# VectorE's moments one block later in three node stages, and aggregates added by GpSimd in the third

## The edit

The lists below are indexed by stage. In stages 1 to 3 the moments of block b-1 now come behind the products of block b and ahead of its statistics; reciprocal and shift in stages 2 and 3 are taken two blocks behind, as in stage 4; the Newton steps of two blocks are spread over two steps, 4 in the even and 9 in the odd one. Lags of normalisation and store grow by one in stages 2 and 3; that of the square root stays. In stage 3 GpSimd adds the aggregates to the rows (`add_rows`), and TensorE's identity products are left to stage 2.

```diff
 RING = 8
 TRING = 4
 SQRT_LAG = [2, 2, 2, 3]
-APPLY_LAG = [4, 3, 3, 4]
-STORE_LAG = [5, 4, 4, 5]
+APPLY_LAG = [4, 4, 4, 4]
+JOINED = [0, 4, 0, 0]
+STORE_LAG = [5, 5, 5, 5]
 A_LEAD = [5, 2, 2, 2]
 QUAD = 4
 NRING = 8
...
 
         node_uses = [len(range(k, NBLK, NRING)) for k in range(NRING)]
 
+        def rows_added(l, b):
+            return b + NBLK * sum(not JOINED[m] for m in range(l))
+
         def node_slot(l, k, turn):
 
             return turn + (l * node_uses[k] + 1)
...
 
                 def aggregate_load(b, k):
                     at = b if isinstance(b, int) else sp.snap(b)
-                    if l in (0, 3):
-                        wait(sp, x_added, b + ({0: 1, 3: NBLK + 1}[l] - NRING) if not isinstance(b, int) or b >= NRING else 0)
+                    if JOINED[l] and (not isinstance(b, int) or b >= NRING):
+                        wait(sp, sc_ready, 2 * (b + (l * NBLK + 1 - NRING)))
                     elif not isinstance(b, int) or b >= NRING:
-                        wait(sp, sc_ready, 2 * (b + (l * NBLK + 1 - NRING)))
+                        wait(sp, x_added, b + (rows_added(l, 1) - NRING))
                     alone(sp, passed["sp"])
                     sp.dma_start(an[:, k].rearrange("p t c -> p (t c)"),
                                  arows[bass.ds(at, 1)].rearrange("o p c -> (o p) c")).then_inc(a_in[k], 16)
...
                     gp.tensor_tensor(x, x, row, ALU.add).then_inc(x_added, 1)
                     angle_steps(*((), (2,), (5,), ())[part])
 
+                def add_rows(b, k, turn):
+                    gp.wait_ge(a_in[k], node_slot(l, k, turn) * 16)
+                    gp.wait_ge(nturned, node_count(l, b))
+                    alone(gp, passed["gp"])
+                    x = xn[:, k].rearrange("p (t c) -> p t c", t=BT)
+                    gp.tensor_tensor(x, x, an[:, k, :, 2:AW], ALU.add).then_inc(x_added, 1)
+
                 def add_both(b, k, turn):
                     kk, tt = back(k, turn, 1, NRING)
                     ka, ta = back(k, turn, APPLY_LAG[3], NRING)
...
                         gp.tensor_tensor(x, x, an[:, k, :, 2:AW], ALU.add).then_inc(x_added, 1)
                     if within(b, 1, NBLK + 1):
                         gp.wait_ge(second_gated, b)
-                        gp.wait_ge(x_added, b + NBLK)
+                        gp.wait_ge(x_added, b + rows_added(l, 0))
                         alone(gp, passed["gp"])
                         x = xn[:, kk].rearrange("p (t c) -> p t c", t=BT)[:, 2:4]
                         gp.tensor_tensor(x, x, second[:, kk % XGR, 0:2], ALU.add).then_inc(first_added, 1)
...
                         bring_gates(b, k)
                     if l == 0:
                         gate_and_add(b, k, turn)
+                    if l == 2 and within(b, 0, NBLK):
+                        add_rows(b, k, turn)
                     if l == 1:
                         bring_marks(b, k, turn)
                     if l == 3:
...
                     mm = nc.tensor.matmul
                     if G == 1:
                         A, B = bank[4 + 2 * (kk % 2)], bank[5 if l == 0 else 5 + 2 * (kk % 2)]
-                        fresh = l == 0
+                        fresh = not JOINED[l]
 
                         def last_tile():
                             if not fresh:
...
                             mm(B[:, 0:F], turned_x[4], sc[l][:, 3 * F + S:4 * F + S], start=fresh, stop=False)
                             mm(B[:, 0:S], turned_x[3], sc[l][:, 3 * F:3 * F + S], start=False, stop=True).then_inc(sc_ready, 1)
 
-                        if fresh:
+                        if l == 0:
                             wait(pe, y_stt, base - 3)
                             alone(pe, passed["pe"])
                             last_tile()
...
                             o, e = c * CH, min((c + 1) * CH, 3 * F)
                             last = mm(A[:, o:e], turned_x[c], sc[l][:, o:e], start=fresh, stop=fresh or c == 3)
                         last.then_inc(sc_ready, 1)
-                        if not fresh:
+                        if l:
                             last_tile()
                     else:
                         two = lambda ap, n: ap.rearrange("p (g c) -> p g c", c=n)
...
                     k2 = k % 2
                     base = b * 2 + 2 * l * NBLK
                     kk, tt = back(k, turn, 1, NRING)
-                    ka = (k - 2) % NRING if k % 2 == 0 else 0
+                    odd = k % 2
+                    ka = (k - 2 - odd) % NRING
                     stt = nc.vector.scalar_tensor_tensor
 
                     v, a, c, found = (bank[7][:, 8 * n:8 * n + 8].rearrange("p (r t) -> p r t", r=2) for n in range(4))
...
                     ops.append(lambda: nc.vector.tensor_copy(R, found))
                     ops.append(lambda: stt(out=shift[:, ka:ka + 2, :], in0=mv[:, ka:ka + 2, :, 0], scalar=-1.0, in1=found,
                                            op0=ALU.mult, op1=ALU.mult))
-                    done = [0]
-                    rooted = l == 0 and k % 2 == 0 and within(b, 2, NBLK + 1)
+                    done = [QUAD if odd else 0]
+                    rooted = l == 0 and within(b, 2, NBLK + 2)
 
                     def root(n=1):
                         for _ in range(n):
                             i = done[0]
-                            if not rooted or i > ROOT_OPS:
+                            if not rooted or i > ROOT_OPS or i >= QUAD and not odd:
                                 return
                             if i == 0:
                                 dve.wait_ge(mv_ready, b)
                             else:
-                                dve.wait_ge(root_chain, (b - 2) * ROOT_OPS + 2 * i)
+                                dve.wait_ge(root_chain, (b - 2 - odd) * ROOT_OPS + 2 * i)
                             if i < ROOT_OPS:
                                 ops[i]().then_inc(root_chain, 2)
                             else:
                                 ops[i]().then_inc(shift_ready, 2)
                             done[0] += 1
 
-                    late = 2 if l == 3 else 1
+                    late = 2
                     ki, ti = back(k, turn, late, NRING)
 
                     def inverse():
...
                             dve.wait_ge(gates_ready, b + 1)
                         else:
                             dve.wait_ge(attr_copied, node_count(l, b))
-                        if l in (0, 3):
-                            dve.wait_ge(x_added, b + {0: 1, 3: NBLK + 1}[l])
+                        if not JOINED[l]:
+                            dve.wait_ge(x_added, b + rows_added(l, 1))
                         alone(dve, passed["dve"])
                         if l == 3:
                             dve.wait_ge(sc_ready, base + 1)
...
                                 last = stt(out=row, in0=ob[:, o:o + F], scalar=gate, in1=row, op0=ALU.mult, op1=ALU.add)
                                 if j == tiles[-1]:
                                     last.then_inc(y_stt, 1)
-                                root()
+                                if odd:
+                                    root()
 
                     def statistics(ks):
                         for j in range(BT):
...
                             last = nc.vector.bn_aggr(mv[:, ks, j, :], stats[:, ks % 2, j, :])
                             if j == BT - 1:
                                 last.then_inc(mv_ready, 1)
-                            root(2 if j == BT - 1 else 1)
+                            if odd:
+                                root()
 
                     if l == 3:
                         if within(b, 0, NBLK):
...
                             inverse()
                             negated_mean()
                         return
-                    if not within(b, 0, NBLK):
+                    if within(b, 0, NBLK):
+                        products()
+                    if within(b, 1, NBLK + 1):
+                        dve.wait_ge(stats_ready, node_count(l, b - 1))
+                        alone(dve, passed["dve"])
+                        moments(kk)
+                    if within(b, 0, NBLK):
+                        dve.wait_ge(y_stt, base + 2)
+                        dve.sem_inc(y_sum, 1)
+                        statistics(k)
+                    else:
                         root(ROOT_OPS + 1)
                         inverse()
                         negated_mean()
-                        return
-                    products()
-                    dve.wait_ge(y_stt, base + 2)
-                    dve.sem_inc(y_sum, 1)
-                    statistics(k)
-                    dve.wait_ge(stats_ready, node_count(l, b))
-                    alone(dve, passed["dve"])
-                    moments(k)
-
-                steps(dve, 0, NBLK + (2 if l == 3 else 1), NODE_STEADY, node_vectors, NRING)
+
+                steps(dve, 0, NBLK + 2, NODE_STEADY, node_vectors, NRING)
 
                 if l == 1:
```

(3 more changed lines are left out.)

## What the kernel has to compute

```python
# layer l, for every node; lin is a block-diagonal 160x160 product
y = x + gate_x * lin(x, W_sc) + gate_agg * aggregate   # layer 0: cos / sin of an angle as gates
x = (y - mean(y)) / sqrt(var(y) + 1e-5)                # layernorm over the 160 numbers
```

## Baseline

| | |
|---|---|
| median of 3 runs | 4779.89 us |
| profiled execution, own time | 4765.23 us |
| its span | 4763.2 us |
| TensorE, products | 3892.8 us busy (82%) |
| VectorE | 2716.4 us (57%) |
| ScalarE | 2204.5 us (46%) |
| GpSimd | 2488.6 us (52%) |
| mean granted TensorE clock | 0.898 of full speed |

### One profiled run, no edit

The page is one execution under the profiler, slowest core; times in us unless marked ns, Lnnn a source line. Parts: engine busy times, 40 slices in busy tenths (PEclk is TensorE's granted clock), DMA queues, the critical chain, the costliest instruction groups (busy, mean ns, idle before and its releaser), DMA issues.

```text
span 4763.2 us, 103759 instructions
## 1 busy us (share of the span) xinstructions
PE 3892.8 (82%) x26652; PEld 3544.0 (74%) x26652; DVE 2716.4 (57%) x10500; ACT 2204.5 (46%) x6014; POOL 2488.6 (52%) x2969
## 2 busy tenths in 40 slices
PE   1788888666588888889978998889988888887887
PEld 1677877665588888877767887777778888887776
DVE  2455555688644444468844444448865555555776
ACT  0222222466532323267733333347764444445777
POOL 1455555688655555466644554430014554456888
PEclk9788888888788888899978788889989999999999
DMA  7511111577511111178821111128851111114776
GB/s 300 206 44 43 42 40 38 172 254 253 168 44 44 42 40 39 29 239 291 288 57 40 44 42 39 37 88 298 297 184 42 41 40 39 37 33 142 241 241 210
DMA packets 424016, 572.42 MB, mean 120 GB/s; under 512 B 218602, under 2 KB 242154, under 8 KB 419594
## 3 DMA queue, kind: packets, MB, share of 16 engines
q1 hardware_dynamic: 280746, 289.68, 20.6%
q10 hardware_dynamic: 61488, 166.57, 9.0%
q0 software_dynamic: 81680, 114.98, 8.9%
HBM read 356.40 MB, written 233.79 MB: 124 GB/s over the span
## 4 chain that ended last, share of the span: by engine, by line
PE 51%; another core or an unknown queue 14%; ACT 11%; issue 10%; DVE 8%; DMA 3%; ACTq 1%; POOL 1%; DVEq 1%; SPq 1%; POOLq 0%
PE bank L797 10%; PE bank L764 9%; PE bank L812 3%; PE bank L807 3%; PE bank L873 3%; PE bank L817 3%; PE bank L771 3%; ACT arena L1042 3%; PE bank L876 3%; PE bank L789 2%; PE bank L820 2%; PE bank L885 2%; PE bank L754 2%; DVE stats L1372 2%
## 5 line engine op out<-in xcount | busy, mean ns | idle before, releaser
L551 POOL DMA_INDIRECT aggregates<-arena,meta x784 | 791.5, 1010 | 1141.3 <-ACT arena L961 340.7
L764 PE MATMUL bank<-same_all,msg 128*98 (+1 forms) x6272 | 856.6, 296 | 0.1
L764 PEld LDWEIGHTS bank<-same_all,msg 128*98 128x98 f32 x6272 | 815.7, 185 | 0.6 <-issue 0.6
L954 ACT ACTIVATE w<-bank 1x162 f32<-1x162 f32 (+1 forms) x784 | 256.3, 327 | 1157.5 <-PE bank L797 660.5
L538 POOL DMA_INDIRECT xg<-x_after,meta x588 | 584.2, 994 | 261.8 <-issue 256.9
L797 PE MATMUL bank<-w,arena 98*128 98x32 f32 (+1 forms) x4704 | 696.0, 288 | 0.0
L1042 ACT ACTIVATE arena<-arena,shift,rstd 128x160 f32<-128x160 f32 x1500 | 658.3, 513 | 61.1 <-DVE shift L1307 58.5
L797 PEld LDWEIGHTS bank<-w,arena 98*128 98x128 f32 x4704 | 663.5, 213 | 0.0
L1218 DVE COPY arena<-bank 98x512 f32<-98x512 f32 x392 | 269.7, 688 | 546.0 <-remote 287.9
L1260 DVE TENSOR_TENSOR arena<-bank,yv 128x192 f32<-128x192 f32 x294 | 105.0, 357 | 720.9 <-PE bank L817 364.8
L1372 DVE BATCH_NORM_STATS2 stats<-arena 128x6 f32<-128x160 f32 x1600 | 454.7, 313 | 43.2 <-DVE arena L1365 8.6
(11 more groups left out here) (155 smaller groups left out, 7600.7 us busy)
## 6 DMA issues: line engine op xcount, KB each, us to landing
arena<-aggregates SPq DMA_DIRECT2D x400, 324.0 KB
x_after<-arena ACTq DMA_DIRECT2D x300, 320.0 KB
arena<-x_after SPq DMA_DIRECT2D x300, 320.0 KB
aggregates<-arena ACTq DMA_DIRECT2D x25, 1296.0 KB, 11.8
arena<-nodes SPq DMA_DIRECT2D x100, 320.0 KB
out<-arena ACTq DMA_DIRECT2D x100, 320.0 KB
same_all<-sorted_dst SPq DMA_DIRECT2D x7, 1792.0 KB, 6.4
aggregates<-arena,meta POOLq DMA_INDIRECT x784
```

What stands on the lines that cost most here:

```text
L551: gp.indirect_dma_start(agg, at, tot[:, kk % TRING, t, 0:AW], None, bounds_check=NP - 1, oob_is_err=False).then_inc(spread[kk], 16)
L764: last = nc.tensor.matmul(bank[5 + t][0:MR, c * P:(c + 1) * P], msg[:, k2, t, c, :], same_all[:, bass.ds(here[t], P)], start=True, stop=True)
```

## Timing with the edit

The kernel now needs 2.3% more time.

The changed kernel took 4897.88 us, the median of 10 runs (4872.23 to 4907.23), against 4782.18 us of the kernel before, the median of 10 runs (4765.61 to 4809.4), among them the three of the table before the change. The ratio over all these runs is 1.0232, 95% interval 1.0206 to 1.0258: slower by about 110 us.

The account below looks back on a forecast made before the run. The prediction took ScalarE's list to bound stages 2 and 3 and VectorE stage 1, with a longer ring through the square root after the change. 4780 + 40 + 3 - 10 = 4813; it predicted 4810 us, range 4755 to 4842.

Parts of the forecast that it names:

- forecast plus 40 us: Node stage 2: copy-to-copy time rises from 3.30 to 3.75 us per block, plus 40 us for 100 blocks.
- a ring of two legs: Stage 2: copy to allowed square root 4.2 us, square root to next copy's end 3.3; two steps take their sum.
- forecast 0 to plus 5 us: Node stage 3: without identity products the shorter first leg leaves a loss of 0 to 5 us.
- about 3.3 us on the first leg: Stage 3: from a copy to the square root it allows takes about 3.3 us without identity products.
- forecast minus 10 us: Node stage 1: two VectorE drains go per pair of blocks, saving 10 us over the stage.
- 7.65 to about 7.45: Stage 1, us for two blocks: two drains go, but the shift ScalarE already waits for comes a step later.
- little to gain from what goes: Stages 2 and 3: neither VectorE's drain nor stage 3's 1.3 us of identity products per block shortens ScalarE's list.
- stage 3 to look like stage 2: Before the change: stage 3's chain of waits is like stage 2's, ScalarE alone, 3.30 us from copy to copy.
- The way to a gain that the prediction named: Square root never waits, stage 1 saves its drains in full, minus 35 us: 4745 us; chance of faster 0.19.
- Its sum: Whole kernel: 4780 + 40 (stage 2) + 3 (stage 3) - 10 (stage 1) = 4813 us.

## Afterwards

### Why the prediction was right in one stage and wrong in two

The main cause of the measured 2.3%: ScalarE, which goes through one list in order, was left waiting for results that the change moved behind the next block's products. In stages 2 and 3 this is the square root, which waits for the moments; with its lag raised from two blocks to three and nothing else changed, stage 2 fell from 378.7 to 335.0 us and stage 3 from 355.0 to 328.8. In stage 1 it is the normalisation, which waits for the shift; with 8 of VectorE's 13 Newton steps for a pair of blocks taken in the even step and 5 in the odd one, in place of 4 and 9, stage 1 fell from 409.1 to 377.9 us. With both edits the kernel is level with the one before (ratio 1.0016, interval 0.9986 to 1.0046).

**Stage 2, forecast plus 40 us, measured plus 47.** The mechanism and nearly the size were right. The prediction priced a ring of two legs: from the end of a copy to the square root that it allows, 4.2 us, and from a square root to the end of the next copy, 3.3. The trace after shows 4.08 and 3.42 in one turn, 3.75 us per block as forecast; over all turns of the timeline the first leg is about 4.3 us, and 378.7 us over 99 steps is 3.83 on the average. (By its own legs, 3.75 against 3.30, the forecast is 45 us for 100 blocks, not 40.) ScalarE stood idle before its square root for 0.9 us in a stretch of 290 us before the change; in 330 us after it, for 22.2 us until the moments came and for 15.5 us that the profile puts down to no wait.

**Stage 3, forecast 0 to plus 5 us, measured plus 28.** The step that failed is "about 3.3 us on the first leg", the leg from a copy to the square root that it allows: over 96 turns of the timeline it took 3.8 us on the average. Undisturbed the forecast size holds, and 60 turns took 3.0 to 3.6 us; 36 took longer, up to 5.7. In the rows below, a copy that started at 3440.62 and ended at 3441.32 was followed by its square root at 3444.60, 3.28 us later. But in the next turn the load of the rows was late, and TensorE, whose list has the transposes of the new block ahead of the products of the old one, started both late and at a lower clock: it had been granted 1.00 of full speed from 3441.30 to 3443.10, then stood idle for 1.87 us, and was granted 0.54 from 3445.30 to 3448.20, the lower of its two levels (1.2 GHz). Timeline of stage 3 after the change:

```profile
3440.62 0.70 ACT L1030 ACTIVATE nT<-bank 128x640 f32<-128x640 f32 x1 [0.78 <-ACT arena L1055]
...
3441.95 1.03 PE L889 MATMUL bank<-sc_cols,nT 128*128 128x128 f32 x8
...
3443.93 0.70 ACT L1030 ACTIVATE nT<-bank 128x640 f32<-128x640 f32 x1 [0.78 <-PE bank L875]
...
3444.60 0.30 ACT L1049 ACTIVATE std<-mv,eps 128x4 f32<-128x4 f32 x1
...
3445.31 1.12 PE L859 MATMUL bank<-ident,arena 128*128 128x128 f32 x5 [1.87 <-DMA arena<-x_after]
...
3446.23 1.86 PE L889 MATMUL bank<-sc_cols,nT 128*128 128x128 f32 x8
...
3448.13 0.67 DVE L1379 SCALAR_TENSOR_TENSOR arena<-bank,attr,arena 128x160 f32<-128x160 f32 x2 [2.54 <-PE bank L889]
```

and the chain of waits has the square root of that turn:

```profile
3450.03 0.30 ACT std L1049
```

From the end of the copy at 3444.63 that is 5.4 us in place of 3.3: TensorE idled 1.87 us for the load and then took 1.86 us for eight products that had taken 1.03. The Trainium skill, in "TensorE: Matmul & The Clock Gate", section "HAM oscillation — how this bites in real kernels", tells of waits for transfers between short bursts of products that send the array back to half rate; this trace agrees, 1.03 against 1.86 us. Of the 36 long turns, 15 had the eight products at 1.24 us or more; in 15 others they began 0.9 us or more after the copy, where about 0.25 is usual; 6 show neither. Late loads and the lower clock do not cost by themselves, as the run with the later square root shows: 92.5 us of waits for loads against 94.3, a granted clock of 0.94 against 0.93, and 328.8 us. In this stage they cost where the ring through the square root passes them on to ScalarE. What made the loads late stays open: before the change TensorE waited for none of them in this stage, and the change both stores the rows one step later and lets TensorE reach its transposes sooner; no run took the late loads away alone.

**Stage 1, forecast minus 10 us, measured plus 27.** The step that failed is "7.65 to about 7.45", the time of two blocks, from which it took two of VectorE's drains (waits of the moments for the statistics just ahead of them). It saw that the shift comes a step later and that ScalarE already waited for it, but charged that ring with only a part of its length. Before the change ScalarE's wait of 46.8 us was free, as TensorE's first product waited for VectorE (98.6 us) and not for the copy. One step later the copy for the next odd block stands behind the shift, and that block's products must come before the next shift: 3.41 us on ScalarE, 1.84 to the end of TensorE's products, 2.65 on VectorE make 7.90 for two blocks, and a turn in which the eight products took 1.71 us in place of 0.93 took 8.52. The granted clock of the stage fell from 0.89 to 0.84; with the Newton steps earlier it was 0.90 again, so it came and went with the longer ring, but how much of the 27 us the lower clock adds no run separates.

**That stages 2 and 3 have little to gain from what goes was right; why, only in part for stage 3.** Stage 3 lost 1.3 us of identity products per block, and VectorE a drain per block. With both waits gone stage 3 takes 328.8 us against 326.8 before, stage 2 331.8 against 331.3, stage 1 381.9 against 381.9. In stages 2 and 3 ScalarE's list of 3.30 us per block was a floor, and it lost nothing. But the prediction took stage 3 to look like stage 2, with the chain of waits on ScalarE alone. Before the change that chain ran along TensorE in stage 3 (85% of it from 3205 to 3515 us), and the identity products (L873) were on it, 3.31 us from block to block:

```profile
3254.30 1.04 PE bank L873 x2
...
3257.61 1.04 PE bank L873 x2
...
3260.92 1.04 PE bank L873 x2
```

So two lists of nearly the same length bounded this stage. The change shortened one, and with both waits gone the chain runs along the other: ScalarE's copies at 3249.83 and 3253.13 are 3.30 us apart. The way to a gain that the prediction named, no wait of the square root and 35 us of drains saved in stage 1, did not come either, as stage 1 is no shorter with both waits gone. Why stage 1 gains nothing from its drains is not settled: there TensorE waits for row loads more often with the Newton steps earlier (51.5 against 15.0 us in 340 us), and no run took those waits away.

The forecast of 4810 us with an upper end of 4842 thus had the direction right and one of three rings nearly in full. Its sum put the loss at 33 us, and about 111 were measured: of the 78 between them, stage 1 makes up 37, stage 3 25 and stage 2 7.

### What to carry to other kernels

When an operation is moved later in one engine's list, follow every result it makes to the lists that wait for it, and raise their lags by the same step, or take the result earlier, as the Newton steps in stage 1; an engine that is busy for 46% of the span, like ScalarE here, can still be the one whose list is full. Price the ring as a sum of legs, from the wait through every engine back to the wait, divided by the blocks it serves, and compare it with the longest list; a wait that was free before says nothing about the same wait one step later. Add to a leg what its engine may meet (a late load ahead in the list, a lower clock), since a closed ring has no slack to absorb it.

### What the runs showed of the hardware

GpSimd's addition slowed one of VectorE's operations, the shift, by up to nine times. The shift writes 4 numbers per partition, and takes two tensors from SBUF. Timeline of stage 3 after the change:

```profile
3465.94 1.43 POOL L671 TENSOR_TENSOR arena<-arena 128x640 f32<-128x640 f32 x1 [2.50 <-PE bank L859]
3466.03 1.35 DVE L1352 SCALAR_TENSOR_TENSOR shift<-mv,rstd 128x4 f32<-128x4 f32 x1
```

The shift lasts until the addition is nearly over. In this kernel 54 shifts of the stage did not overlap an addition and took 0.14 to 0.16 us; 43 overlapped one by more than 0.05 us and had a median of 0.77 us. The line of the shift in stage 3, with the square root one block later, where more of them meet an addition (shortest/median/longest ns):

```profile
L1352 DVE SCALAR_TENSOR_TENSOR shift<-mv,rstd x100: 134/779/1403, 3263.9 to 3590.8; 128x4 f32<-128x4 f32 x100
```

and for the changed kernel with the identity products back, where GpSimd adds nothing:

```profile
L1352 DVE SCALAR_TENSOR_TENSOR shift<-mv,rstd x100: 139/145/164, 3314.2 to 3682.4; 128x4 f32<-128x4 f32 x100
```

VectorE's products, with one tensor in PSUM, kept their median, 376 ns before the change and 373 after it. The Trainium skill, in "GPSIMD Engine Reference", section "1. Specifications", says that GpSimd's way to SBUF is shared with VectorE and contended by instructions with two inputs in SBUF; the trace agrees, with the shift slowed and the products not. Here it cost little if anything: the stage takes 328.8 us with these slow shifts and a later square root, against 326.8 before the change.
